# One pass for a second convolution with split weights, and two early weight splits in place of four

### What is the reference?

```python
out = relu(bn(conv1x1(x, w1)))        # 256 -> 64
out = relu(bn(conv3x3(out, w2)))      # 64 -> 64, padded by 1
out = bn(conv1x1(out, w3))            # 64 -> 256
x = relu(x + softplus(residual_scale) * out)
t = tokens(x)                         # 16 x 196 tokens of 256
t = t + attention(layernorm(t))       # 16 heads of 16, linear attention
t = t + moe(layernorm(t))             # 8 experts, 256 -> 1024 -> 256, gelu, top 2
```

### Which lines change?

The second convolution runs one product a tap, with the weights' leading part in columns 0 to 63 and their rest in 64 to 127 of one tile, w2c. The two sums land on the two halves of the partitions; ScalarE copies the upper half to SBUF (cr), VectorE adds it to the lower half in PSUM, and statistics, coefficients and apply of this layer work on 64 partitions. The rest of the third convolution's input is made by VectorE for every chunk, where GpSimd made every second one. EARLY goes from 4 to 2: GpSimd splits units 0 and 1 once all padded input is written, and units 2 and 3 are split in the slots. The first convolution's weights are loaded from ScalarE's queue instead of SyncE's.

```diff
@@ -49,7 +49,7 @@
 BSET = FF + C
 UNITS = 2 * E
 UW = 2 * FF
-EARLY = 4
+EARLY = 2
 
 
 
@@ -176,8 +176,8 @@
             relu = mem("relu", [128, 2, CW])
             w1s = mem("w1s", [128, 2, 128])
             w2s = mem("w2s", [128, 9, MID])
-            w2h = mem("w2h", [128, 9, 2, MID], FR)
-            w2l = mem("w2l", [128, 9, 2, MID], FR)
+            w2c = mem("w2c", [128, 9, 2, MID], FR)
+            cr = mem("cr", [128, 2, CW])
             w3s = mem("w3s", [128, C])
             w3h = mem("w3h", [128, C], FR)
             w3l = mem("w3l", [128, C], FR)
@@ -222,7 +222,8 @@
         s_wl = sem("conv_weights_rest")
         s_ph = sem("conv_input_leading")
         s_pl = sem("conv_input_rest")
-        s_pp = sem("conv_input_rest_by_pool")
+        s_cr = sem("conv_products_of_rest_kept")
+        s_cs = sem("conv_products_summed")
         s_sp = sem("softplus_steps")
         S = {st: {en: sem(f"{st}_steps_of_{en}") for en in STEPS[st]} for st in STEPS}
         s_rows = [sem(f"normalised_rows_written{a}") for a in range(RING // 2)]
@@ -301,10 +302,6 @@
                     sp.dma_start(img[:, 4 * q:4 * q + 4, k * HW:(k + 1) * HW],
                                  x[4 * q:4 * q + 4, k * 128:(k + 1) * 128, :].rearrange("b p n -> p b n")
                                  ).then_inc(s_x[q], 16)
-                if q == 0:
-                    for m in range(2):
-                        sp.dma_start(w1s[:, :, m * MID:(m + 1) * MID],
-                                     w1t.rearrange("(k p) m -> p k m", p=128)).then_inc(s_w1, 16)
             sp.dma_start(vecs[:, :, :, :], norms).then_inc(s_wc, 16)
             for h in range(2):
                 part = slice(h * MID, (h + 1) * MID)
@@ -451,22 +448,11 @@
                 pool.tensor_tensor(part_lo[a], raw[a], part_hi[a].bitcast(F32), ALU.subtract).then_inc(s_lo, 1)
 
             pool.wait_ge(s_wh, 2)
-            pool.tensor_tensor(w2l[:, :, :, :], w2s[:, :, :].unsqueeze(2).to_broadcast([128, 9, 2, MID]),
-                               w2h[:, :, :, :].bitcast(F32), ALU.subtract).then_inc(s_wl, 1)
+            pool.tensor_tensor(w2c[:, :, 1, :], w2s[:, :, :], w2c[:, :, 0, :].bitcast(F32),
+                               ALU.subtract).then_inc(s_wl, 1)
             pool.tensor_tensor(w3l[:, :], w3s[:, :], w3h[:, :].bitcast(F32), ALU.subtract).then_inc(s_wl, 1)
-            for u in range(2):
-                split_rest(u)
-
-
-            pool.wait_ge(s_lo, 2)
-            for c in range(1, CHUNKS, 2):
-
-                pool.wait_ge(s_ph, CHUNKS + c + 1)
-                pool.wait_ge(s_ca, CHUNKS + c + 1)
-                at = mid2[MID:128, c * CW:(c + 1) * CW]
-                pool.tensor_tensor(at, relu[MID:128, c % 2, :], at.bitcast(F32), ALU.subtract).then_inc(s_pp, 1)
-            pool.wait_ge(s_pp, CHUNKS // 2)
-            for u in range(2, EARLY):
+            pool.wait_ge(s_pl, CHUNKS)
+            for u in range(EARLY):
                 split_rest(u)
 
             def norm_bias(i):
@@ -545,24 +531,22 @@
                 act.copy(part_hi[a], raw[a]).then_inc(s_hi, 1)
 
 
+            for m in range(2):
+                act.dma_start(w1s[:, :, m * MID:(m + 1) * MID],
+                              w1t.rearrange("(k p) m -> p k m", p=128)).then_inc(s_w1, 16)
             act.wait_ge(s_wc, 16 * NCW)
-            act.copy(w2h[:, :, :, :], w2s[:, :, :].unsqueeze(2).to_broadcast([128, 9, 2, MID])).then_inc(s_wh, 1)
+            act.copy(w2c[:, :, 0, :], w2s[:, :, :]).then_inc(s_wh, 1)
             act.copy(w3h[:, :], w3s[:, :]).then_inc(s_wh, 1)
             for u in range(2):
                 split_leading(u)
 
             def apply(layer, c):
 
-                if layer == 0 and c >= 2:
-                    act.wait_ge(s_pl, c - 1)
-                elif layer == 1 and c < 2:
-                    act.wait_ge(s_pl, CHUNKS - 1 + c)
-                elif layer == 1 and c % 2:
-                    act.wait_ge(s_pp, c // 2)
-                elif layer == 1:
-                    act.wait_ge(s_pl, CHUNKS + c // 2)
-                act.activation(relu[:, c % 2, :], ps_chunk(c), ACT.Relu, bias=coef[:, layer, 1, 0:1],
-                               scale=coef[:, layer, 0, 0:1]).then_inc(s_ca, 1)
+                if layer or c >= 2:
+                    act.wait_ge(s_pl, CHUNKS * layer + c - 1)
+                n = (128, MID)[layer]
+                act.activation(relu[0:n, c % 2, :], ps_chunk(c, n), ACT.Relu, bias=coef[0:n, layer, 1, 0:1],
+                               scale=coef[0:n, layer, 0, 0:1]).then_inc(s_ca, 1)
 
             act.wait_ge(s_fin, 1)
             for c in range(CHUNKS):
@@ -572,8 +556,11 @@
             act.activation(rs[:, 2:3], rs[:, 1:2], ACT.Exp, scale=-1.0).then_inc(s_sp, 1)
             act.wait_ge(s_sp, 3)
             act.activation(rs[:, 4:5], rs[:, 3:4], ACT.Ln).then_inc(s_sp, 1)
-            for u in range(2, 4):
-                split_leading(u)
+            for c in range(CHUNKS):
+                act.wait_ge(s_conv, CHUNKS + c + 1)
+                if c >= 2:
+                    act.wait_ge(s_cs, c - 1)
+                act.copy(cr[0:MID, c % 2, :], ps[MID:128, c, 0:CW]).then_inc(s_cr, 1)
             act.wait_ge(s_fin, 2)
             for c in range(CHUNKS):
                 apply(1, c)
@@ -742,20 +729,16 @@
                 pe.wait_ge(s_pl, c + 1)
                 for t in range(9):
                     r, d = t // 3, t % 3
-                    for n, w in enumerate((w2h, w2l)):
-                        last = pe.matmul(ps_chunk(c), w[:, t, :, :].rearrange("p a o -> p (a o)"),
-                                         pv[:, 2 * c:2 * c + 2, r:r + SIDE, d:d + SIDE],
-                                         start=(t == 0 and n == 0), stop=(t == 8 and n == 1))
+                    last = pe.matmul(ps_chunk(c), w2c[:, t, :, :].rearrange("p a o -> p (a o)"),
+                                     pv[:, 2 * c:2 * c + 2, r:r + SIDE, d:d + SIDE],
+                                     start=(t == 0), stop=(t == 8))
                 last.then_inc(s_conv, 1)
 
             for c in range(CHUNKS):
                 for h in range(2):
                     n = 2 * c + h
                     pe.wait_ge(s_ca, CHUNKS + n + 1 if n < 8 else 2 * CHUNKS + n - 7)
-                    if c % 2:
-                        pe.wait_ge(s_pp, c // 2 + 1)
-                    else:
-                        pe.wait_ge(s_pl, CHUNKS + c // 2 + 1)
+                    pe.wait_ge(s_pl, CHUNKS + c + 1)
                     for k, w in enumerate((w3h, w3l)):
                         last = pe.matmul(ps_chunk(n % 8), w[:, h * 128:(h + 1) * 128], mid2[:, c * CW:(c + 1) * CW],
                                          start=(k == 0), stop=(k == 1))
@@ -1048,20 +1031,22 @@
                                 ALU.subtract).then_inc(s_pl, 1)
             V.scalar_tensor_tensor(out=rs[:, 1:2], in0=rs[:, 0:1], scalar=-1.0, in1=rs[:, 0:1], op0=ALU.mult,
                                    op1=ALU.max).then_inc(s_sp, 1)
+            dve.wait_ge(s_sp, 2)
+            V.tensor_scalar(rs[:, 3:4], rs[:, 2:3], 1.0, None, ALU.add).then_inc(s_sp, 1)
             for c in range(CHUNKS):
                 dve.wait_ge(s_conv, CHUNKS + c + 1)
-                stat(V.bn_stats(bst[:, 0, c, :], ps_chunk(c)))
-                if c == 0:
-                    dve.wait_ge(s_sp, 2)
-                    V.tensor_scalar(rs[:, 3:4], rs[:, 2:3], 1.0, None, ALU.add).then_inc(s_sp, 1)
-            coefficients(1, 128, 1)
+                dve.wait_ge(s_cr, c + 1)
+                V.tensor_tensor(ps_chunk(c, MID), ps_chunk(c, MID), cr[0:MID, c % 2, :], ALU.add).then_inc(s_cs, 1)
+                dve.wait_ge(s_cs, c + 1)
+                stat(V.bn_stats(bst[0:MID, 0, c, :], ps_chunk(c, MID)))
+            coefficients(1, MID, 1)
             for c in range(CHUNKS):
                 dve.wait_ge(s_ca, CHUNKS + c + 1)
-                V.tensor_copy(mid2[:, c * CW:(c + 1) * CW], relu[:, c % 2, :]).then_inc(s_ph, 1)
-                if c % 2 == 0:
-                    dve.wait_ge(s_ph, CHUNKS + c + 1)
-                    at = mid2[MID:128, c * CW:(c + 1) * CW]
-                    V.tensor_tensor(at, relu[MID:128, c % 2, :], at.bitcast(F32), ALU.subtract).then_inc(s_pl, 1)
+                hi = mid2[0:MID, c * CW:(c + 1) * CW]
+                V.tensor_copy(hi, relu[0:MID, c % 2, :]).then_inc(s_ph, 1)
+                dve.wait_ge(s_ph, CHUNKS + c + 1)
+                V.tensor_tensor(mid2[MID:128, c * CW:(c + 1) * CW], relu[0:MID, c % 2, :], hi.bitcast(F32),
+                                ALU.subtract).then_inc(s_pl, 1)
             for c in range(CHUNKS):
                 for h in range(2):
                     dve.wait_ge(s_ca, 2 * CHUNKS + 2 * c + h + 1)
```

### Where does the old version spend its time?

One profiled execution on the slowest core, in us unless ns is written; L12 is line 12 of the kernel. 1 busy time (PEld: TensorE's weight loads), 2 busy tenths in 40 slices (PEclk: granted clock), 3 DMA queues, 4 the chain that ended last, 5 costly groups with the idle time before them and its releaser, 6 DMA issues.

```text
span 779.1 us, 15117 instructions
## 1 busy us (share of the span) xinstructions
PE 637.5 (82%) x3970; PEld 559.5 (72%) x3971; DVE 503.4 (65%) x1655; ACT 335.5 (43%) x730; POOL 274.3 (35%) x242
## 2 busy tenths in 40 slices
PE   6296257998898897634899899999999999999992
PEld 3195146776777786523799798798898889899982
DVE  1835879998998999683455455554564565455551
ACT  1332467777665553201344344344444344444440
POOL 5601512212354455451333323333332333233321
PEclk9698769999998899655999899999999999999997
DMA  9930598887765312135123736546264462742221
GB/s 257 308 139 0 205 397 316 309 278 263 264 246 174 122 59 64 33 126 166 26 40 55 231 74 192 134 139 183 41 197 120 117 202 40 208 123 41 42 28 14
DMA packets 44137, 116.39 MB, mean 149 GB/s; under 512 B 6268, under 2 KB 32832, under 8 KB 37952
## 3 DMA queue, kind: packets, MB, share of 16 engines
q1 hardware_dynamic: 33344, 100.97, 37.4%
q0 software_dynamic: 10752, 14.92, 11.7%
HBM read 68.19 MB, written 47.68 MB: 149 GB/s over the span
## 4 chain that ended last, share of the span: by engine, by line
PE 42%; DMA 4%; issue 3%; DVE 2%; DVEq 1%; POOL 1%; ACT 0%; ACTq 0%; POOLq 0%
PE ps L920 36%; PE ps L947 5%; DMA xr<-normalised_rows,ids 4%; PE ps L913 2%; DVE hTl L1470 1%; DVEq L1483 1%; DVE yb L1497 1%; POOL out L518 1%; DVE ys L1502 0%; ACTq L675 0%; ACT hTh L699 0%; POOL xr L509 0%; DVEq L1479 0%; DVE wsel L1511 0%; ACT ids L676 0%
## 5 line engine op out<-in xcount | busy, mean ns | idle before, releaser
L518 POOL DMA_INDIRECT out<-ys,ids_add x56 | 88.2, 1575 | 243.5 <-DVE meta L1514 125.2
L920 PE MATMUL ps<-wset,hTh 128*128 x896 | 159.8, 279 | 6.7 <-DVE hTl L1470 6.7
L920 PEld LDWEIGHTS ps<-wset,hTh 128*128 128x128 f32 x896 | 139.8, 188 | 14.2 <-issue 10.2
L920 PE MATMUL ps<-wset,xrTh 128*128 x448 | 147.1, 410 | 0.5
L693 ACT ACTIVATE hb<-hb 128x512 f32<-128x512 f32 x112 | 70.5, 632 | 130.7 <-DVE hb L1491 130.4
L920 PE MATMUL ps<-wset,hTl 128*128 x448 | 124.7, 278 | 0.0
L1497 DVE TENSOR_TENSOR yb<-ps,bset 128x256 f32<-128x256 f32 x56 | 23.8, 424 | 120.5 <-PE ps L920 120.5
L920 PEld LDWEIGHTS ps<-wset,xrTh 128*128 128x128 f32 x448 | 82.0, 192 | 17.5 <-issue 2.4
L1491 DVE TENSOR_TENSOR hb<-ps,bset 128x512 f32<-128x512 f32 x112 | 76.0, 685 | 23.0 <-PE ps L920 22.3
L920 PE MATMUL ps<-wset,xrTl 128*128 x224 | 89.4, 399 | 0.0
L699 ACT CAST hTh<-ps 128x512 fp32r<-128x512 f32 x112 | 60.3, 589 | 67.0 <-PE ps L947 67.0
(11 more groups left out here) (196 smaller groups left out, 1127.0 us busy)
## 6 DMA issues: line engine op xcount, KB each, us to landing
split_weights<-wset SPq DMA_DIRECT2D x16, 2048.0 KB, 7.6
wset<-split_weights SPq DMA_DIRECT2D x32, 1024.0 KB, 5.2
wset<-in_ew SPq DMA_DIRECT2D x16, 1024.0 KB, 10.7
bset<-in_eb SPq DMA_DIRECT2D x8, 640.0 KB, 4.2
normalised_rows<-rows SPq DMA_DIRECT2D x8, 404.2 KB
img<-in_x SPq DMA_DIRECT2D x8, 392.0 KB, 6.5
out<-img SPq DMA_DIRECT2D x16, 196.0 KB
xr<-normalised_rows,ids POOLq DMA_INDIRECT x56, 2.8
```

Of the source, the lines that this page charges most:

```text
L518: pool.indirect_dma_start(out, bass.IndirectOffsetOnAxis(ids_add[:, r % 2, :], 0), ys[:, r % 2, :], None, compute_op=ALU.add).then_inc(s_a ...
L920: last = pe.matmul(dst, rows_k[:, k * 128:(k + 1) * 128], wset[:, bass.ds(column(k) + rest, width)], start=(k == 0 and n == 0), stop=(k == ...
```

### What were the times without the change?

| | |
|---|---|
| time, median of 3 | 784.09 us |
| profiled execution: its time, its span | 780.84 us, 779.1 us |
| mean granted TensorE clock | 0.92 of full speed |
| busy over the span: PE, DVE, ACT, POOL | 637.5, 503.4, 335.5, 274.3 us |

### Did it help?

The kernel now needs 2.7% less time.

The changed kernel takes 761.10 us (median of 5 runs, 760.15 to 764.49) against 784.09 us (780.12 to 788.25). The medians lie 23 us apart; the ratio of the runs, 0.9732 with a 95% interval of 0.9699 to 0.9764, puts the gain at 21 us, 18.5 to 23.6. Its profiled execution took 764.49 us, with a span of 762.7 us, so the two profiled executions are only 16.4 us apart; the table behind the experiments shows in which stretches the rest went.

What follows compares the result with a forecast made beforehand. The prediction took one serial chain to bound the kernel up to the first slot, then VectorE to pace the slots. Terms: 8.5 + 2.7 + 10.8 - 4.6 = 17.4 us, so 784.1 becomes 766.7 us, range 758 to 775.

Steps and rivals of the forecast that it cites:

- GpSimd's two early splits hold VectorE's first coefficients: First coefficients: 128x1 operations wait 4.42 us for GpSimd's splits instead of 0.16; splits put behind the padding save 8.5 us.
- The single pass gives 10.8 us: Second convolution, bound by TensorE: 72 fewer of 144 products save 13.8 us, VectorE ends some 3 us behind; net 10.8.
- The splits might hold the additions from PSUM: Second convolution: GpSimd's splits may hold VectorE's new additions as they held the small operations; up to 8 us lost.
- The later pair of splits no longer holds the last coefficients: Last statistics: the later split pair no longer runs under them, where one small operation took 2.83 us; 2.7 us saved.
- Two more splits in the slots cost their full 4.6 us: Attention slots: two added splits, 2.28 us of VectorE each, cost 4.6 us on a nearly full engine.
- The earlier load of the first weights: Start of the first convolution: loading its weights earlier was counted as nothing.
- The rival, that two more units of transfers pace the slots: Slots: 6 MB more split transfers cost 19 us, not 4.6; with held additions 784 us; within 1% given 0.09.

### Why was the prediction right in its cause and missed in several of its sizes?

The forecast was 766.7 us, 758 to 775; measured were 761.1 us. The main cause of the gain is that the three convolutions, their statistics and their coefficients are one chain that sets when the attention slots (the pipeline behind the convolutions) begin, and the change shortens it in three places: the slots begin at 68.4 us instead of 94.4 us. With both main parts undone, the two passes and the early place of GpSimd's splits, the kernel took 781.4 us against 760.4 us for the changed one on the same chip.

- *GpSimd's two early splits hold VectorE's first coefficients, some 8.5 us.* Right. Two operations on a single column took 4.42 us each before, and take 0.16 us now. ScalarE's first use of these coefficients comes 9.7 us earlier. The other 1.2 us are two more operations held by GpSimd's work on the convolution weights (0.8 us, which the forecast left out) and an earlier start (0.4 us). With the splits alone put back ahead of the padding, the slots began 7.7 us later and the kernel took 770.2 us, at 0.988 of the kernel before instead of 0.973: some 12 us, 7 to 17 with both intervals, of which the traces show the 7.7. The Trainium skill's page "SBUF — State Buffer", section "SBUF: two separate sides", says why only some operations suffer: GpSimd shares a pair of ports with VectorE operations that read two tensors in SBUF or run in a two-port mode, as an exclusive lock for a whole instruction. The traces agree: under a split, two-input operations lasted 3.51 and 4.23 us, one-input operations 0.15 us.
- *The single pass gives 10.8 us: 13.8 us of products, less about 3 us by which VectorE comes out behind.* Right in kind, too small: 13.2 us. This is the first mis-sized term. TensorE was busy 15.99 us instead of 30.48 us, so the products gave 14.5 us; VectorE, at 0.55 us for an addition and 0.57 us for the statistics of a chunk, caught up with TensorE's 1.8 us a chunk, so the tail cost only 1.5 us more than before (the last statistics end 2.1 us after the last product; it was 0.6 us). With two passes alone put back the slots began 13.2 us later (769.9 us, 0.988 of the kernel before).
- *The splits might hold the additions from PSUM, for up to 8 us.* They did not: the additions took 0.55 us through 9.19 us of GpSimd work, and the same behind it. Only one of their two inputs lies in SBUF.
- *The later pair of splits no longer holds the last coefficients, 2.7 us.* Right in the trace: 2.83 us became 0.15 us. The stretch it lies in became 3.1 us shorter. This part was not undone by itself, and the runs do not show that the time gained by it: with both main parts undone this stretch stays short, and the time is 0.997 of the kernel before, within the noise.
- *Two more splits in the slots cost their full 4.6 us, because VectorE paces the slots.* Wrong; this is the second mis-sized term. The slots took 262.2 us before, and 263.6 and 262.0 us in two profiles after. With the two subtractions cut to 16 columns, the two slots that held them took 27.06 us instead of 28.15 us: 4.24 us of work cost 1.1 us. Over all profiles these two slots took 26.9 and 27.1 us without the subtractions and 28.0 to 28.7 us with them. VectorE's idle time took 1.5 us of the work, and its other operations got shorter by about 1.6 us, for a cause that was not tested. A share of 94% busy (18.73 of 20 us) did not mean that time added to the engine lengthens the slot by as much.
- *The earlier load of the first weights counts for nothing.* The first product began at 7.51 us before, when these weights had landed, and at 6.20 to 6.35 us in six profiles with the earlier load: 1.2 to 1.3 us. Of this 0.4 us was left at the first coefficients in the changed kernel's first profile and 1.2 us in its second (they began at 21.27 us before, at 20.89 and 20.07 us after), as the time of the first convolution itself varied. The load was not undone by itself.
- *The rival, that two more units of transfers pace the slots and cost 19 us there,* is ruled out by the same stretch: the five profiles that have the two units in the slots show 262.0 to 264.7 us, 2.5 us more than before at most.

Chain terms measured: 9.7 + 13.2 + 3.1 = 26.0 us, where the forecast had 22.0; slots: -0.2 to 2.5 us, where it had 4.6. Both misses point the same way, so the forecast fell 5.6 us short of the gain by the medians (3.6 us by the ratio). Had all 26.0 us reached the time, it would have been 758.1 us, at the edge of the range; the gain is 23.0 us by the medians (21 by the ratio), and part of the difference lies behind the slots. The changed kernel's second profile has a span 21.8 us below that of the kernel before; there the stretch from the finished row table to the experts' first rows took 1.2 us more and the experts 3.3 us more. Whether the change causes this is open: the experts' code is the same, and their stretch varied between 388.8 and 397.4 us over seven profiles.

### What carries over to other kernels?

Look for long GpSimd work on SBUF beside a dependent chain of tiny VectorE operations: operations that take microseconds on one column show it (4.42 us here, 0.16 us undisturbed), and work moved to a stretch where VectorE reads PSUM held none of its operations here. When a term is added to an engine that is busy nine tenths of a pipelined stage, take its duration as the upper bound of its price: here 4.2 us of added work cost 1.0 to 1.8 us, since idle time took up a part and the engine's other operations got shorter. Nor is a busy record all work: the 4.42 us ones were a 0.16 us operation that waited. A serial stage ahead of a pipeline passed most of its savings on here: 21.4 us on the chain came out as 21 us between the medians and 18.6 us between the means.

### What did the runs show of the hardware that was not expected?

VectorE's addition with one input in PSUM and one in SBUF (64x392, 0.55 us) ran beside GpSimd's 128x2048 subtraction without delay, while operations on two SBUF columns lasted until its end (up to 4.42 us); a copy from SBUF to SBUF was held as well (1.02 instead of 0.36 us under a 1.02 us GpSimd operation).

In the kernel before, that copy and its undisturbed neighbour:

```profile
72.45 0.36 DVE L1060 CAST mid<-relu 128x392 fp32r<-128x392 f32 x1
...
72.95 1.02 POOL L467 TENSOR_TENSOR mid<-relu,mid 64x392 fp32r<-64x392 f32 x1 [40.64 <-DVE mid L1060]
...
73.17 1.02 DVE L1060 CAST mid<-relu 128x392 fp32r<-128x392 f32 x1 [0.35 <-ACT relu L564]
```

The same kernel gets TensorE's clock back at different times from run to run. In the stretch from 79 to 88 us (about the second slot) the changed kernel's two profiles show granted clocks of 0.52 and 0.61, a mixture of the levels 1.2 and 2.4 GHz, after a stretch in which TensorE had mostly waited (busy 2.42 of 10.60 us and 2.50 of 10.65 us just before, at 0.50); the third slot's statistics came 17.3 and 16.6 us after the first slot's. First profile, then second:

```profile
79.00:88.00 9.00, 7.26 (x24) 5.74 (x24) 5.66 (x20) 4.13 (x7) 2.36 (x2) 0.52 1.03 383
```

```profile
79.00:88.00 9.00, 7.26 (x29) 6.13 (x28) 5.66 (x20) 4.65 (x9) 2.28 (x2) 0.61 1.03 390
```
